# First loads without waits, on-chip transposes for two context groups and the first x, and key/value projections moved to later steps

## The diff under test

The waits between the first loads are gone, and the query weight comes ahead of the value weight. The contexts of groups 0 and 1 and the first x are transposed as fp32 by TensorE into PSUM banks 0 to 3 and split from there into their float16 parts; groups 2 and 3 and the other x still go by DMA. Four projection tiles instead of eight stand ahead of step 0, none in step 0, and the rest in steps 1 to 9. A projection runs its high times high matmuls first, and the first projection and the first query wait for each part only where it is used. The maxima use bank 7 in place of banks 0 to 3. VectorE, ScalarE and GpSimd run their parts in the new order.

```diff
@@ -30,10 +30,10 @@
 
 NSTEP = NU + 16
 
-KV_STEPS = {-1: 8, 0: 3, 1: 3, 2: 3, 3: 3, 4: 3, 5: 3, 6: 3, 7: 2, 8: 1}
-
-AMAX = ("ctx0", "wk", "wv", "ctx1", "wq", "ctx2", "ctx3", "wo", "v")
-AMAX_BANK = (0, 1, 2, 3, 7, 0, 7, 5, 5)
+KV_STEPS = {-1: 4, 1: 3, 2: 4, 3: 3, 4: 3, 5: 3, 6: 3, 7: 3, 8: 3, 9: 3}
+
+AMAX = ("ctx0", "wk", "wq", "wv", "ctx1", "ctx2", "ctx3", "wo", "v")
+AMAX_BANK = (7, 7, 7, 7, 7, 7, 7, 5, 5)
 
 NW, ND, NJ = 36, 12, 36
...
+            return 5 if i % 2 == 0 else 6
+
+        def ct_part(g, a):
+
+            return CT4[g][:, a, :, :].rearrange("p j (k t) -> p (j k) t", t=128)[:, :, 0:SK]
+
+        ct_banks = PB[:, 0:4, :].rearrange("p j (k t) -> p (j k) t", t=128)[:, :, 0:SK]
 
...
@@ -333,8 +340,6 @@
         def sp_ctx_turn(e, g):
 
             e.wait_ge(s_clo, g + 1)
...
         def sp_attention(e):
             e.dma_start(id32[:], eye).then_inc(s_id, 16)
             sp_ctx_load(e, 0)
-            e.wait_ge(s_cx, 16)
             e.dma_start(WLD[0], wk.rearrange("(k p) e -> p k e", p=128)).then_inc(s_wld[0], 16)
             sp_x_load(e, 0)
-            e.wait_ge(s_wld[0], 16)
-            e.dma_start(WLD[1], wv.rearrange("(k p) e -> p k e", p=128)).then_inc(s_wld[1], 16)
             for a, t in ((ck, cosk), (sk, sink)):
                 e.dma_start(a[:], t).then_inc(s_tab, 16)
-            e.dma_start(WLD[2], wq.rearrange("(k p) e -> p k e", p=128)).then_inc(s_wld[2], 16)
+            e.dma_start(WLD[1], wq.rearrange("(k p) e -> p k e", p=128)).then_inc(s_wld[1], 16)
             for a, t in ((cq, cosq), (sq, sinq)):
                 e.dma_start(a[:], t).then_inc(s_tab, 16)
-            sp_ctx_turn(e, 0)
+            e.dma_start(WLD[2], wv.rearrange("(k p) e -> p k e", p=128)).then_inc(s_wld[2], 16)
             sp_ctx_load(e, 1)
-            sp_swap(e, 0, 4 * SK)
-            sp_swap(e, 1, 4 * SK)
-            sp_x_turn(e, 0)
+            for n in range(4):
+                sp_swap(e, n, 4 * SK)
             sp_x_load(e, 1)
-            sp_ctx_turn(e, 1)
-            sp_ctx_load(e, 2)
-            sp_swap(e, 2, 4 * SK)
-            sp_swap(e, 3, 4 * SK)
             for s in range(NSTEP):
                 b, c = divmod(s, 4)
...
                         sp_swap(e, ROT["k", i], 4 * SK)
-                if s == 0:
+                if s == 1:
+                    sp_ctx_load(e, 2)
+                if s == 3:
                     sp_ctx_turn(e, 2)
                     sp_ctx_load(e, 3)
-                if s == 3:
+                if s == 6:
                     sp_ctx_turn(e, 3)
-                if s == 7:
+                if s == 8:
                     e.wait_ge(s_v, 12)
                     e.dma_start(WLD[3], wo.rearrange("(k p) e -> p k e", p=128)).then_inc(s_wld[3], 16)
 
...
             e.wait_ge(s_ar, n + 1)
-            e.matmul(PB[:, AMAX_BANK[n], 128:129], ones[:], amr[0:1, n:n + 1], start=True, stop=True).then_inc(s_ab, 1)
-
-        def pe_kv(e, i):
+            e.matmul(PB[:, AMAX_BANK[n], 128 + n:129 + n], ones[:], amr[0:1, n:n + 1], start=True, stop=True).then_inc(s_ab, 1)
+
+        def pe_turn_ctx(e, g):
+
+            e.wait_ge(s_cx, 16 * (g + 1))
+            if g == 0:
+                e.wait_ge(s_id, 16)
+            else:
+                e.wait_ge(s_xlo, 2)
+            for j in range(4):
+                for k in range(4):
+                    t = e.transpose(PB[:, j, k * 128:k * 128 + SK], CX[0:SK, j, k * 128:(k + 1) * 128], id32[0:SK, 0:SK])
+            t.then_inc(s_tp, 1)
+
+        def pe_turn_x(e, h):
+
+            e.wait_ge(s_ln, 2 * h + 2)
+            if h == 0:
+                e.wait_ge(s_clo, 1)
+            for j in range(2 * h, 2 * h + 2):
+                for k in range(4):
+                    t = e.transpose(PB[:, j, k * 128:(k + 1) * 128], X[:, j, k * 128:(k + 1) * 128], id32[:])
+            t.then_inc(s_tp, 1)
+
+        def pe_kv(e, i, s=-1):
 
             g, r = divmod(i, 8)
             pk = bank[kv_bank(i)]
-            before = i - 1 if i >= 29 else i - 2
-            if before >= 0:
-                kv_empty(e, before)
-            if r == 0:
-                e.wait_ge(s_ct, 16 * (g + 1))
-            if i in (0, 4):
-                e.wait_ge(s_wlo, i // 4 + 1)
-            n = 0
-            for k in range(4):
-                for a, xa in THREE:
+            if i >= 2:
+                kv_empty(e, i - 2)
+            if kv_bank(i) == 6 and s >= 8:
+                e.wait_ge(s_a, s - 7)
+            if r == 0 and g == 1:
+                e.wait_ge(s_clo, 2)
+            if r == 0 and g >= 2:
+                e.wait_ge(s_ct, 16 * (g - 1))
+            if i == 4:
+                e.wait_ge(s_wlo, 3)
+            for n, (a, xa) in enumerate(THREE):
+                if i == 0 and n == 0:
+                    e.wait_ge(s_whi, 1)
+                    e.wait_ge(s_chi, 1)
+                elif i == 0:
+                    e.wait_ge((s_clo, s_wlo)[n - 1], 1)
+                for k in range(4):
                     if r < 4:
                         t = e.matmul(pk[:, 0:4 * SK].rearrange("p (b s) -> p b s", b=4), WK[:, a, k, r * 128:(r + 1) * 128],
-                                     CT[g][:, xa, :, k, 0:SK], start=(n == 0), stop=(n == 11))
+                                     CT[g][:, xa, :, k, 0:SK], start=(n == 0 and k == 0), stop=(n == 2 and k == 3))
                     else:
-                        t = e.matmul(pk[0:SK, :], CT[g][:, xa, r - 4, k, 0:SK], WV[:, a, k, :], start=(n == 0), stop=(n == 11))
-                    n += 1
+                        t = e.matmul(pk[0:SK, :], CT[g][:, xa, r - 4, k, 0:SK], WV[:, a, k, :],
+                                     start=(n == 0 and k == 0), stop=(n == 2 and k == 3))
             t.then_inc(s_k if r < 4 else s_v, 1)
 
...
+            if c == 0 and b:
+                e.wait_ge(s_xt, 16 * b)
+            for n, (a, xa) in enumerate(THREE):
+                if u == 0 and n == 0:
+                    e.wait_ge(s_whi, 2)
+                    e.wait_ge(s_xhi, 2)
+                elif u == 0:
+                    e.wait_ge((s_xlo, s_wlo)[n - 1], 2)
+                for k in range(4):
                     t = e.matmul(BQ_.rearrange("p (j t) -> p j t", j=4), WQ[:, a, k, c * 128:(c + 1) * 128],
-                                 XT[b % 2][:, xa, :, k, :], start=(n == 0), stop=(n == 11))
-                    n += 1
+                                 XT[b % 2][:, xa, :, k, :], start=(n == 0 and k == 0), stop=(n == 2 and k == 3))
             t.then_inc(s_q, 1)
 
...
@@ -600,35 +631,38 @@
             t.then_inc(s_sum, 1)
 
         def pe_attention(e):
+            pe_turn_ctx(e, 0)
             for n in (0, 1):
                 pe_amax(e, n)
                 pe_amax_all(e, n)
-            pe_kv(e, 0)
+            for i in (0, 1, 2):
+                pe_kv(e, i)
+            pe_turn_x(e, 0)
             pe_amax(e, 2)
             pe_amax_all(e, 2)
-            pe_kv(e, 1)
-            pe_amax(e, 3)
-            pe_amax_all(e, 3)
-            for i in (2, 3, 4):
-                pe_kv(e, i)
-            pe_amax(e, 4)
-            pe_amax_all(e, 4)
-            for i in (5, 6, 7):
-                pe_kv(e, i)
+            pe_turn_x(e, 1)
+            pe_kv(e, 3)
             for s in range(NSTEP):
                 b, c = divmod(s, 4)
                 kv = list(kv_at(s))
-                amax = {0: 5, 2: 6, 9: 7, 10: 8}.get(s)
+                amax = {2: 5, 5: 6, 10: 7, 11: 8}.get(s)
                 if 0 <= s - 7 < NU:
                     pe_scores(e, s - 7)
                 if s < NU:
                     pe_queries(e, s)
+                if s == 0:
+                    pe_amax(e, 3)
+                    pe_amax_all(e, 3)
+                if s == 1:
+                    pe_turn_ctx(e, 1)
+                    pe_amax(e, 4)
+                    pe_amax_all(e, 4)
                 if amax is not None:
                     if amax == 7:
                         kv_empty(e, 31)
                     pe_amax(e, amax)
                 for i in kv[:1]:
-                    pe_kv(e, i)
+                    pe_kv(e, i, s)
                 if 0 <= s - 2 < NU:
                     pe_largest(e, s - 2)
...
 
         def act_ctx(e, g):
             e.wait_ge(s_cu, 4 * g + 2)
-            if g == 0:
+            if g < 2:
+                e.wait_ge(s_tp, (1, 4)[g])
+                if g:
+                    e.wait_ge(s_wlo, 3)
+                e.activation(ct_part(g, 0), ct_banks, ACT.Copy, scale=cun[:, g, 1:2]).then_inc(s_chi, 1)
+                return
+            if g == 2:
                 e.wait_ge(s_const, NCONST)
             else:
-                e.wait_ge(s_ct, 16 * g)
+                e.wait_ge(s_ct, 16)
             e.activation(CS[0:SK, 0, :, :], CX[0:SK], ACT.Copy, scale=cun[0:SK, g, 1:2]).then_inc(s_chi, 1)
...
@@ -685,25 +725,27 @@
                              scale=rs1[b % 2][:, j:j + 1]).then_inc(s_ln, 1)
 
         def act_x_high(e, b):
+            if b == 0:
+                for h in range(2):
```

(160 more changed lines are left out.)

14 lines of the change are left out of this document (2 added, 12 removed).

## The computation

```python
def xattn(q, ctx, Wq, Wk, Wv, Wo):            # q = layernorm(x): (16, 512, 512); ctx: (16, 120, 512); 16 heads of 32
    q, k, v = q @ Wq, ctx @ Wk, ctx @ Wv
    qh, kh, vh = split(q), split(k), split(v)
    qh, kh = rope(qh), rope(kh)
    attn = softmax(einsum('bhqd,bhkd->bhqk', qh, kh) / sqrt(32), axis=-1)
    return merge(einsum('bhqk,bhkd->bhqd', attn, vh)) @ Wo

x = x + xattn(layernorm(x), ctx, Wq, Wk, Wv, Wo)
x = x + ffn(layernorm(x), w_gate, w_up, w_down)   # act_qdq: 16-bit rounding by the maximum of the whole tensor
```

## The kernel as it stood

| what | value |
|---|---|
| median of three runs | 2434.16 us (2432.11 to 2439.43) |
| the profiled execution's own time | 2446.6 us |
| its span in the trace | 2444.7 us |
| mean granted TensorE clock | 0.968 |
| TensorE busy | 2251.5 us, 92% |
| VectorE busy | 1712.5 us, 70% |
| ScalarE busy | 1284.4 us, 53% |
| GpSimd busy | 607.5 us, 25% |

### Profiler output for the unedited kernel

How to read it: one execution, slowest core, us unless ns; L and a number is a source line. 1 busy time by engine, 2 the same in 40 slices (tenths; PEclk the granted TensorE clock), 3 DMA queues, 4 the chain that set the end, 5 groups by cost and what they waited for, 6 DMA issues and landing times.

```text
span 2444.7 us, 32311 instructions
## 1 busy us (share of the span) xinstructions
PE 2251.5 (92%) x12763; PEld 1002.3 (41%) x12763; DVE 1712.5 (70%) x1750; ACT 1284.4 (53%) x1184; POOL 607.5 (25%) x432
## 2 busy tenths in 40 slices
PE   4698999999998759999999899999999499999999
PEld 2353343333433224444444344444444144444444
DVE  5466788887886646645553179888888797777772
ACT  3235454454543303322332288888887587777771
POOL 2463444444443201100110045444444000000000
PEclk9899999999999979999999999999999799999999
DMA  7443656465555656788876498777778365555551
GB/s 184 108 131 92 169 161 178 142 184 150 163 148 160 152 151 201 243 266 249 269 246 214 176 332 309 291 288 287 289 287 309 147 234 217 216 217 215 217 218 60
DMA packets 307913, 505.57 MB, mean 207 GB/s; under 512 B 208172, under 2 KB 210476, under 8 KB 270892
## 3 DMA queue, kind: packets, MB, share of 16 engines
q1 hardware_dynamic: 307756, 503.45, 62.8%
HBM read 248.83 MB, written 186.65 MB: 178 GB/s over the span
## 4 chain that ended last, share of the span: by engine, by line
PE 78%; DVE 7%; issue 6%; DMA 3%; POOL 3%; ACT 2%; SPq 2%; DVEq 0%; POOLq 0%; ACTq 0%
PE banks L1250 41%; PE banks L1647 19%; PE banks L535 5%; PE banks L577 4%; PE banks L516 2%; PE banks L554 2%; PE banks L594 1%; DVE MX L983 1%; PE banks L599 1%; PE banks L498 1%; DVE A L956 1%; POOL AH L1117 1%; PE banks L495 1%; POOL QW L1076 1%; DMA AH<-in_ctx 1%
## 5 line engine op out<-in xcount | busy, mean ns | idle before, releaser
L1647 PE MATMUL banks<-W,OH 128*128 128x512 f16 x2304 | 501.1, 381 | 37.1 <-DVE OH L1726 37.1
L1250 PE MATMUL banks<-XB,W 128*128 128x512 f16 x2304 | 500.3, 381 | 22.9 <-DMA XB<-XC 22.9
L1250 PE MATMUL banks<-XB,WT 128*128 128x512 f16 x2304 | 500.4, 381 | 8.2 <-DMA XB<-xt_s 8.2
L1270 ACT ACTIVATE OB<-banks,uns 128x512 f32<-128x512 f32 x384 | 254.3, 683 | 425.9 <-PE banks L1250 419.4
L1647 PEld LDWEIGHTS banks<-W,OH 128*128 128x128 f16 x2304 | 226.1, 98 | 312.1 <-issue 39.5
L1250 PEld LDWEIGHTS banks<-XB,W 128*128 128x128 f16 x2304 | 226.1, 98 | 297.1 <-DMA XB<-XC 23.4
L1250 PEld LDWEIGHTS banks<-XB,WT 128*128 128x128 f16 x2304 | 226.1, 98 | 282.5 <-DMA XB<-xt_s 8.7
L1515 POOL TENSOR_TENSOR PR<-GS,OB 128x2048 f32<-128x2048 f32 x47 | 225.4, 4795 | 274.3 <-ACT OB L1270 254.7
L1339 DVE TENSOR_REDUCE amx<-OB 128x1 f32<-128x2048 f32 x48 | 109.7, 2285 | 241.5 <-ACT OB L1270 241.5
L577 PE MATMUL banks<-XC,AH 128*128 128x512 f16 x768 | 182.9, 389 | 16.8 <-DVE RX L943 16.7
L535 PE MATMUL banks<-XD,WQ 128*128 128x512 f16 x768 | 187.2, 396 | 0.0
(11 more groups left out here) (213 smaller groups left out, 2832.8 us busy)
## 6 DMA issues: line engine op xcount, KB each, us to landing
g_s<-OB SPq DMA_DIRECT2D x48, 1024.0 KB, 5.7
GL<-g_s SPq DMA_DIRECT2D x48, 1024.0 KB, 8.2
up_s<-OB SPq DMA_DIRECT2D x48, 1024.0 KB, 4.9
XA<-up_s SPq DMA_DIRECT2D x32, 1024.0 KB, 9.3
gq_s<-GQ SPq DMA_DIRECT2D x48, 512.0 KB, 5.2
XD<-gq_s SPq DMA_DIRECT2D x48, 512.0 KB, 6.7
XA<-in_x SPq DMA_DIRECT2D x16, 1024.0 KB, 7.2
QW<-QE SPq DMA_DIRECT2D x128, 128.0 KB, 2.8
```

What stands on the lines that cost most here:

```text
L1250: t = e.matmul(pk[:].rearrange("p (j t) -> p j t", j=4), WT[w][:, ot, wa, kk, :], XB[i % 2][:, xa, :, kk, :], start=(kk == 0 and wa == 0 a ...
L1270: e.activation(OB[n % 3][:, r, :], bank[k % 8][:], ACT.Copy, scale=uns[:, 12 * w + ot:12 * w + ot + 1]).then_inc(s_ev, 1)
L1647: t = e.matmul(pk[:].rearrange("p (r n) -> p r n", r=4), OH[i % 2][:, a, ot, j * 128:(j + 1) * 128], WD[:, :, c, wa, o4, :], start=(ot == ...
```

## A guess before measuring

TensorE was taken to bound most of the span, but to wait at the start for loads, maxima, splits and transposes. Gains of 26 + 6 + 4 less 3 made 33 us, giving 2401 us, range 2387 to 2419.

## Measured

About level: a run takes 0.45% less time than it did.

The changed kernel takes 2425.52 us, the median of 11 runs (2416.01 to 2433.39), beside 2436.08 us for the kernel before on the same chip: a ratio of 0.9955 with the interval 0.9942 to 0.9967, or some 11 us. 2401 us was predicted, with 2387 to 2419 as the range. The direction was right, the size a third of it.

What follows compares the result with a forecast made beforehand.

Steps and rivals of the forecast that it cites:

- The first projection at about 20 us, the first query near 40 in place of 64.6: At the start: DMA transposes off the way and loads without waits bring first projection to about 20 us, first query near 40.
- The value weight and context 1 hold step 1 until 52 to 58 us, and idle time up to there is near 28 us: Step 1 waits for value weight, context 1's maximum and low parts; TensorE idle near 28 us, not 54.5, gaining 26 us.
- After that enough projections are left to keep TensorE fed: After step 1's wait, about 52 to 58 us: remaining projections keep TensorE supplied with work; no separate size given.
- Steps 7 to 9 fill gaps, some 6 us: In steps 7 to 9: projections spread over them fill gaps there, gaining some 6 us.
- Clock gives 4 us, transposes cost 3: On TensorE: fewer matmuls at reduced clock gain some 4 us; 48 fp32 transposes cost 8, about 5 in idle time, leaving 3.
- The feared way to the other side: Loads begun together delay first context, key weight or rotation transfers; VectorE's order stalls TensorE in steps; about 2445 us; slower 0.02.

## Review

### Why the prediction was wrong

It forecast 2401 us by 26 us of idle time gained at the start, 6 us of gaps filled and 4 us of better clock, less 3 us for added transposes, 33 us in all. 11 us came: 2425.52 us beside 2436.08. TensorE won its lead at the start as forecast, and lost most of it again in steps 3 to 9, because other engines had not won it too and because part of its own work had only been put off.

- "The first projection at about 20 us, the first query near 40 in place of 64.6": right. They begin at 19.62 and 35.40 us. With the waits between the first loads put back, the first query began at 35.63 us and the kernel took 2426.87 us, so the lead comes from the rest of the new start (transposes on TensorE, the query weight first, fewer tiles ahead of the first query), which was not taken apart further.
- "The value weight and context 1 hold step 1 until 52 to 58 us, and idle time up to there is near 28 us": right. The values begin at 53.55 us, and TensorE is idle for 23.5 us of the first 60; up to the query of step 3 its idle time fell by 28.1 us (54.5 to 26.4), where 26 were forecast.
- "After that enough projections are left to keep TensorE fed": this step failed, and it is the main cause. Steps 3 to 6 hold the same twelve projection tiles as before, yet take 67.8 us in place of 49.9 (66.7 to 71.4 us in four more traces of kernels with the same work there). Idle time there rose from 2.6 to 15.5 us, and the granted clock fell from 1.00 to 0.90 behind the pauses, which made TensorE's work 5 us longer. The number of tiles was not what fed it. Each step also needs contexts and x prepared (a low part on VectorE, a DMA transpose) and rotated keys and queries returned by VectorE's adds. Before, context 2 and x 1 were prepared ahead of the query of step 3, at 123.22 us, while TensorE idled; with that query at 79.97 us the same preparation falls behind it: context 2 is transposed at 98.76 us where it was 97.25. With VectorE's long operations of steps 2 to 5 cut to a sixteenth and the DMA of the same steps thinned (TensorE's tiles all in place, that part of the preparation left out), the stretch took 54.6 us at a clock of 1.00 and the kernel 2409.35 us, 16 us less than with the change. With VectorE's cut alone the stretch was 61.4 us and with the DMA's alone 63.9 us: together they bring 13.2 us, more than the 6.4 and 3.9 us of each, as where one is thinned the other still holds. 4.7 of the 17.9 us lost stay unexplained. Putting only the rotation's adds ahead of the long operations gave 2426.74 us: a 4.92 us and a 7.87 us wait went, a 7.04 us and a 6.13 us wait came. So the cause is this preparation on VectorE and in the DMA together and not one place in VectorE's order; what each wait of the chain costs by itself is not shown.
- "Steps 7 to 9 fill gaps, some 6 us": too high, and its counterpart was overlooked. Idle time there fell only from 3.8 to 1.7 us, as there was no more to fill. Six tiles more cost these steps 11.1 us. That is no loss by itself, as the tiles were taken from the start, but it means that 15 of the 43 us of lead at the query of step 3 (53.6 us busy until then in place of 68.7) were only work put off. With the last six tiles cut to one matmul each the kernel took 2410.77 us, 15 us less, so putting tiles off to there saved nothing. From the query of step 3 on, 6 us of idle time were to be gained and 12.1 us were lost (13.4 before, 25.5 after).
- "Clock gives 4 us, transposes cost 3": the first came out in sum, the second was mis-sized. TensorE's busy time up to the first output projection is 190.3 us in place of 186.9, a cost of 3.4 us where a gain of 1 was expected. The 48 transposes are busy for 7.5 us of it; the prediction charged 3, as 5 of its 8 us would fall into idle time, but the 28.1 us above already counts time filled by transposes as idle time saved, so here they are charged in full. All other work became 4.0 us shorter, the size forecast, though by luck: steps 3 to 6 lost 5 us to the slower clock and the rest gained 9.

The sum measured is 28.1 - 12.1 - 3.4 = 12.6 us at the first output projection (12.7 by its start, 242.19 in place of 254.85 us), and the timed gain is 11 us. The sum is of one trace of each kernel; with the waits between the first loads put back, or with the order of a few adds or of one load changed, the time stayed within 2 us but the first output projection began at 248.3 to 249.7 us, so it holds to some 6 us. With the held steps relieved and the six late tiles light, the kernel took 2399.2 us. That removes work too, so it shows that these two places are large enough for what was missing, not that the prediction could be had for nothing.

The feared way to the other side, late context and key weight at the start, did not come about: the first context landed at 8.5 us in place of 7.8. Its other half, waiting inside the steps, did: 12.9 us of idle time more in steps 3 to 6, nearly a third of the 43 us of lead.

### What to carry to other kernels

A lead of the bound engine at one event is a gain only if the engines behind it have the same lead: compare, at that event, what the others have already prepared and how much of the bound engine's own work has merely been put off. When idle time at a start vanishes, list what other engines did in it; that work must now fit between the steps, and if several long operations meet in one step, changing their order may only move the wait, while less work in them shortens it. That spreading them over more steps would do the same was not tried.

### What the runs showed of the hardware

- The rotation's add on VectorE (128x480, fp32, two SBUF inputs) took 0.65 us by itself and 1.63 us beside GpSimd's multiply:

```profile
87.89 0.65 DVE L884 TENSOR_TENSOR W<-W,QW 128x480 f32<-128x480 f32 x1
...
91.82 1.19 POOL L1121 TENSOR_TENSOR W<-QE,ck 128x480 f32<-128x480 f32 x1
91.89 1.63 DVE L884 TENSOR_TENSOR W<-W,QW 128x480 f32<-128x480 f32 x1 [3.35 <-POOL QW L1130]
92.97 1.61 POOL L1130 TENSOR_TENSOR QW<-QW,sk 128x480 f32<-128x480 f32 x1
```

  The Trainium skill, "GPSIMD Engine Reference", section 8 "Key points", says that GpSimd shares its SBUF interfaces with VectorE, with contention where a VectorE instruction has two SBUF inputs; these rows agree (1.63 us beside 0.65).
- A context's DMA transpose held SyncE for 6.24 us and had landed 9.7 us after its issue began; with a 960 KB load issued 0.7 us ahead of it in the same queue these were 10.79 and 12.8 us. The load then landed in 10.0 us and not 8.4, so that of 3.8 us of earlier issue 2 us of earlier landing were left.
